# Layer 0 of a two-layer graph kernel: the selects, gathers and folds of extra rounds put at other places of the step

### What does this kernel compute?

```python
mask = adj != 0
def body(_, mrows):                       # 64 rows of the mask at a time
    vals = jnp.max(jnp.where(mrows[:, :, None], X[None, :, :], neg), axis=1)
    has_nbr = jnp.any(mrows, axis=1)
    return (None, jnp.where(has_nbr[:, None], vals, 0))
_, out = lax.scan(body, None, mask.reshape(n // CHUNK, CHUNK, n))

x = _layernorm(x + _L0_gnn_ref(x, adj), axis=-1)
x = _layernorm(x + _L1_gnn_ref(x, W, a, adj, 8192), axis=-1)   # masked attention
```

### Which lines change?

`sel_x` gets a buffer per block. The select of a block's first extra round is made at the end of the step before (at the group's first step still at its start) and has its own semaphore. TensorE gathers that round at the end of the step, as before, and waits there for the last fold from `ps_x`. VectorE folds it in the following step, between the first and the second pair fold. Rounds after the first are selected and folded there too, and TensorE gathers them in the following step, behind both pairs and ahead of `ranks`. A group is given free after its last folds, in the next group's first step. The chunk's last step does its own folds and further rounds itself.

```diff
-        sel_x = sb0("sel_x", [P, CHUNK], BF16)
+        sel_x = sb0("sel_x", [P, BLOCKS, CHUNK], BF16)
...
+            def gather_first(g, k):
+                nth = pe.snap(firsts, min_val=1, max_val=MAX_SLOTS)
+                kept = pe.snap(slots, min_val=1, max_val=MAX_SLOTS)
+                pe.wait_ge(x_first, nth)
+                pe.wait_ge(x_maxed, kept)
+                carry(pe)
+                gather(ps_x[:, :], g * BLOCKS + k, sel_x[:, k, :]).then_inc(x_gathered, 1)
+                pe.reg_add(firsts, firsts, 1)
+                pe.reg_add(slots, slots, 1)
+
+            def gather_more(more, g, k):
+                with pe.If(more > 1):
+                    rounds = rounds_of(pe, more)
+                    with pe.Fori(1, rounds):
+                        nth = pe.snap(laters, min_val=1, max_val=MAX_SLOTS)
+                        pe.wait_ge(x_sel, nth)
+                        carry(pe)
+                        gather(ps_x[:, :], g * BLOCKS + k, sel_x[:, k, :]).then_inc(x_gathered, 1)
+                        pe.reg_add(laters, laters, 1)
+                        pe.reg_add(slots, slots, 1)
...
                             last.then_inc(pair_done[p], 1)
+                        if j > 0:
+                            gather_more(*late)
                         ranks(b + 2 * BLOCKS, ga, k)
...
                         with pe.If(more > 0):
-                            rounds = rounds_of(pe, more)
-                            base = pe.snap(slots, min_val=0, max_val=MAX_SLOTS)
-                            with pe.Fori(0, rounds) as e:
-                                gather_extra(base + e, g * BLOCKS + k)
-                            pe.reg_add(slots, slots, rounds)
+                            gather_first(g, k)
+                        late = (more, g, k)
+                        if j == CU - 1:
+                            gather_more(*late)
...
+            def select_first(slot, q):
+                dve.tensor_scalar(sel_x[:, q, :], code[:, slot, q, :], cap_k[:, PICKS:PICKS + 1], 128.0 - PICKS,
+                                  ALU.min, ALU.is_equal).then_inc(x_first, 1)
...
+            def keep_extras(more, slot, q, b):
+                with dve.If(more > 0):
+                    rounds = rounds_of(dve, more)
+                    base = dve.snap(slots, min_val=1, max_val=MAX_SLOTS)
+                    keep_extra(base, b)
+                    with dve.If(rounds > 1):
+                        with dve.Fori(1, rounds) as e:
+                            dve.tensor_scalar(sel_x[:, q, :], code[:, slot, q, :],
+                                              cap_k[:, bass.ds(e + PICKS, 1)], code_k[:, bass.ds(e + PICKS, 1)],
+                                              ALU.min, ALU.is_equal).then_inc(x_sel, 1)
+                            keep_extra(base + e, b)
+                    dve.reg_add(slots, slots, rounds)
...
-                        more = more_of(dve, word, k)
-                        with dve.If(more > 0):
-                            select_extra(three_apart[g], k, 0)
+                        if k == 0:
+                            more = more_of(dve, word, 0)
+                            with dve.If(more > 0):
+                                select_first(three_apart[g], 0)
                         keep_pair(b, j, c, 0)
+                        if j > 0:
+                            keep_extras(*late, b)
+                            if k == 0:
+                                dve.sem_inc(groups_done, 1)
...
                         keep_solo(b, j, c)
-                        with dve.If(more > 0):
-                            rounds = rounds_of(dve, more)
-                            base = dve.snap(slots, min_val=0, max_val=MAX_SLOTS)
-                            keep_extra(base, b)
-                            with dve.If(rounds > 1):
-                                with dve.Fori(1, rounds) as e:
-                                    select_extra(three_apart[g], k, e)
-                                    keep_extra(base + e, b)
-                            dve.reg_add(slots, slots, rounds)
-                    dve.sem_inc(groups_done, 1)
+                        late = (more, three_apart[g], k)
+                        if j == CU - 1:
+                            keep_extras(*late, b)
+                            dve.sem_inc(groups_done, 1)
+                        if k + 1 < PICKS:
+                            more = more_of(dve, word, k + 1)
+                            with dve.If(more > 0):
+                                select_first(three_apart[g], k + 1)
```

### Where does the old version spend its time?

The page is one execution under the profiler, slowest core; times in us unless marked ns, Lnnn a source line. Parts: engine busy times, 40 slices in busy tenths (PEclk is TensorE's granted clock), DMA queues, the critical chain, the costliest instruction groups (busy, mean ns, idle before and its releaser), DMA issues.

```text
span 7526.0 us, 124310 instructions
## 1 busy us (share of the span) xinstructions
PE 5897.0 (78%) x34171; PEld 3541.0 (47%) x34583; DVE 6182.6 (82%) x7168; ACT 4948.5 (66%) x7899; POOL 18.9 (0%) x35
## 2 busy tenths in 40 slices
PE   0499998998898989998999898854477767677766
PEld 0144443443444444444444344422476766677766
DVE  0688887888888988988898888853799998989897
ACT  0577675776666766766677666632577777777776
POOL 1000000000000000000000000000000000000000
PEclk9999999999999999999999999976788889888888
DMA  0233332332333333333333233310221122121221
GB/s 28 65 95 95 90 92 72 93 93 80 90 90 88 95 85 88 97 91 88 90 95 94 81 90 86 89 35 14 84 61 61 61 61 63 59 64 59 64 61 59
DMA packets 310996, 573.54 MB, mean 76 GB/s; under 512 B 34956, under 2 KB 168800, under 8 KB 310128
## 3 DMA queue, kind: packets, MB, share of 16 engines
q1 hardware_dynamic: 310256, 565.24, 26.4%
HBM read 422.60 MB, written 141.43 MB: 75 GB/s over the span
## 4 chain that ended last, share of the span: by engine, by line
PE 35%; DVE 29%; issue 24%; ACT 4%; DVEq 4%; SPq 3%; DMA 1%; ACTq 0%; another core or an unknown queue 0%
PE ps L621 25%; DVE best L791 7%; DVE wts L906 4%; PE ps L710 3%; DVE best L799 3%; DVE wts L941 3%; SPq L275 2%; DVE sel_all L780 2%; DVE best L809 2%; DVE wts L911 2%; PE ps L702 2%; ACT pen L517 2%; ACT wts L511 2%; PE ps L603 2%; PE ps L612 1%
## 5 line engine op out<-in xcount | busy, mean ns | idle before, releaser
L621 PE MATMUL ps<-sel_all,parts 128*128 128x512 bf16 x15312 | 3782.0, 385 | 215.9 <-DVE best L791 173.4
L791 DVE TENSOR_TENSOR best<-best,ps 128x1024 f32<-128x1024 f32 x2048 | 2472.8, 1214 | 369.8 <-issue 199.5
L621 PEld LDWEIGHTS ps<-sel_all,parts 128*128 128x128 bf16 x15600 | 1474.8, 99 | 1924.8 <-issue 219.0
L426 ACT ACTIVATE code<-ps 128x512 bf16<-128x512 f32 x1050 | 623.6, 594 | 1107.5 <-PE ps L612 1010.9
L702 PE MATMUL ps<-identf,wts 128*128 128x128 f32 x4096 | 593.0, 295 | 672.9 <-DVE wts L941 671.4
L710 PE MATMUL ps<-hid,wT 128*128 128x128 f32 x8192 | 1062.0, 289 | 1.8 <-ACT wT L531 0.9
L710 PEld LDWEIGHTS ps<-hid,wT 128*128 128x128 f32 x8192 | 1029.5, 206 | 6.1 <-ACT wT L531 5.6
L421 ACT ACTIVATE adj_t<-ps 128x512 bf16<-128x512 bf16 x1050 | 613.8, 585 | 366.6 <-PE ps L603 366.6
L702 PEld LDWEIGHTS ps<-identf,wts 128*128 128x128 f32 x4096 | 505.1, 153 | 713.6 <-DVE wts L941 608.3
L409 ACT ACTIVATE adj_b<-adj_i 128x635 bf16<-128x635 int32 x844 | 615.1, 729 | 179.5 <-DMA adj_i<-in_adj 169.7
L780 DVE TENSOR_SCALAR sel_all<-code,cap_k 128x2560 bf16<-128x2560 bf16 x833 | 732.0, 879 | 0.0
(11 more groups left out here) (136 smaller groups left out, 2874.7 us busy)
## 6 DMA issues: line engine op xcount, KB each, us to landing
adj_i<-in_adj SPq DMA_DIRECT2D x848, 317.5 KB, 3.3
pen_scratch<-pen_o SPq DMA_DIRECT2D x844, 158.8 KB, 3.3
pen<-pen_scratch SPq DMA_DIRECT2D x256, 512.0 KB, 3.8
x_all<-in_x SPq DMA_DIRECT2D x13, 317.5 KB
m_x<-in_x SPq DMA_DIRECT2D x16, 256.0 KB, 2.6
dcol<-d_scratch SPq DMA_DIRECT2D x1, 4096.0 KB, 11.9
out_x<-x_all SPq DMA_DIRECT2D x4, 1024.0 KB, 7.5
counts<-code SPq DMA_DIRECT2D x209, 5.0 KB
```

The costliest lines, as they stand in the source:

```text
L621: last = pe.matmul(dst, parts[:, part, blk, :], picked, start=(part == 0), stop=(part == 2))
L791: dve.tensor_tensor(acc, acc, got, ALU.max).then_inc(pair_kept[p], 1)
```

### How long did it take before?

| | |
|---|---|
| median of 3 runs | 7538.55 us (7532.34 to 7539.68) |
| profiled execution | 7527.65 us, span 7526.0 us |
| TensorE matmul busy | 5897.0 us, 78% |
| VectorE busy | 6182.6 us, 82% |
| ScalarE busy | 4948.5 us, 66% |
| ps<-sel_all matmuls, L621 | 3782.0 us, x15312 |
| pair folds, L791 | 2472.8 us, x2048 |

### Did it help?

The edit saved 1.5% of the run time.

The changed kernel takes 7419.86 us, the median of four runs (7417.36 to 7426.0), against 7538.43 us: 118.6 us less, a ratio of 0.9846 with an interval of 0.9828 to 0.9863. All of it lies in layer 0. From the first to the last solo fold, layer 0 took 4647.4 us in the trace before and 4532.0 us in the trace after, 115.4 us less.

What follows compares the result with a forecast made beforehand. TensorE and VectorE were taken to bound the kernel together where the change acts. 50 + 30 + 25 = 105 us less than 7538.55 gave 7433.55, say 7435 us, 8 times in 10 between 7330 and 7545 us.

Steps and rivals of the forecast that it cites:

- the term of 50 us: Extra fold at its step's end: one step later its 81.5 us wait for the gather nearly goes, 50 us less.
- that of 25 us: TensorE's 185.2 us of waits for further rounds: about 1 us of each covered by pair 1's gather, 25 us less.
- The register work behind the fold: Ahead of the next pair fold: less register and branch work, 30 of 193.6 us of "issue" won.
- The way to the other side: Fold between pair folds releases second pair later, TensorE stalls: 0.3 us per round, about 96 us, 7635 us; slower 0.17.

### Why was the prediction right on the time and wrong on two of its terms?

The forecast was 7435 us, 105 us less, and 7419.86 us came, 118.6 us less. The direction and the size held; of the three terms that made up the 105 us, one fell, one was right in its sum though nearly all of it came at one place, and one was less than half of what came. That the total came so near is luck in part: the term of 50 us gave some 8 us, that of 25 us gave 55, and 27 us came in steps that the sum did not count with.

**The main cause: the rounds after a block's first hold TensorE up for less long, and its clock falls less often.** Only 49 of 1040 blocks have two or more extra rounds, but the steps behind them won 55.2 of the 115.4 us that layer 0 won, the largest part of it. With these blocks' folds and further rounds alone moved, the same steps won 52.3 us; with the folds of single rounds alone moved, 10.1 us. TensorE's wait for the selects of extra rounds fell from 185.2 to 131.5 us. In a block looked at it fell from 3.10 to 1.91 us, because the second pair is now gathered while VectorE folds the first, and VectorE's folds of the second pair and the solo block no longer stand inside the wait. After the 3.10 us the next matmuls ran at half the clock: three of them took 1.46 us and not 0.81. In layer 0 the half clock was granted for 266 us before and 130 us after.

Whether the low clock, and not VectorE's chain, can carry much of this was tried alone: 16 matmuls of no use ahead of each such wait, with the order of work unchanged, brought 69.3 us, 60.9 us of layer 0's gain in these same steps. How the 55.2 us divide between the shorter wait and the clock was not measured. Scaled by the half-clock time in these steps (205 us before, 17 us with those matmuls, 77 us with the change), the clock would be some 40 us of it, an estimate.

The Trainium skill, "TensorE: Matmul & The Clock Gate", section "What's actually happening", tells of the two levels, 1.2 GHz after idling and 2.4 GHz under load; the traces agree, with grants of 0.5 and 1 and nothing between.

The prediction counted 25 us for these rounds: about 1 us less of each wait, where 0.8 us was measured, and part of that lost again at the second pair's fold. What the clock loses after the wait it put at nothing. That term was undersized, not wrong in kind.

**The step that failed: the extra fold's wait for its gather.** The prediction took the 81.5 us that the extra folds waited for TensorE to be the waits of first rounds, which one step of delay would remove, and counted 50 us. 73.3 us are still there. The waits were 67 before and 67 after, and 67 is the number of rounds after a block's first: each of these is gathered right after its select, in either order. The folds of the 254 first rounds had not waited at all: in the trace before, none of them has idle time of VectorE ahead of it.

**The register work behind the fold: about the right sum, by another way.** The prediction expected less register and branch work behind the extra fold and counted 30 of the 193.6 us there. The 193.6 us did go from ahead of the pair folds, but 98.7 us of waiting behind the extra fold came up ahead of the next select. The steps after a single round won 33.1 us, 31.2 us of it at the 40 group starts alone, so that the sum agrees is luck. At a group start the fold had stood ahead of VectorE's read of the word that holds the next group's round counts, and the engine waits for its own fold before it goes on, so the read was fully exposed. With only that read put ahead of the fold, in the old order, the kernel took 7494.44 us, about 40 us less, with 33.3 us won at these 40 group starts in its trace, and the gap at one of them fell from 2.01 to 1.18 us. In the second to fourth step of a group the gap did shrink (1.15 to 0.65 us in one step), but the step won only 0.15 us on average: the fold now waits for the pair fold ahead of it and no longer overlaps. In the fifth step 0.38 us were lost: the fold had filled a wait of VectorE there. 119 x 0.15 and 43 x -0.38 cancel, but for 1 us. With less code behind the fold in both orders (see the next paragraph), moving the fold still made the fifth step 0.47 us longer, 5.59 and not 5.12 us.

**What the change left lying.** The larger cost of a single round was not where its fold stood but the code behind it. The count of rounds and the branch over the loop of further rounds ran behind the fold, 0.41 us in the records of one of 205 such steps. With that branch put ahead of the fold and nothing moved, the old kernel took 7435.8 us, 103 us less, 0.44 us of it in each of these steps; with it the changed kernel took 7346.75 us. This also explains why each half of the change, built with such code, beat the whole: 7348.1 us with only the blocks of several rounds moved, 7394.85 us with only the single folds moved.

**The way to the other side** was that the second pair would be released later and TensorE stall where extra steps follow each other. The cost is real but small: TensorE's matmuls waited 173.4 us for pair folds before and 167.6 us after, though its weight loads waited 332.4 and not 201.4 us; and of the steps after a single round only the group's fifth got longer, 43 steps by 16.4 us in all.

**What stays open.** 27.1 us of the gain lie in steps that follow no extra round, 14.5 us of them at group starts. For these 14.5 us the traces point at a branch. Of these group starts, 107 have no extra round of their own either. There the first pair fold started on average 0.74 us after the solo fold before, and 0.63 us after it with the change, which runs its test for an extra fold behind that pair fold and no longer ahead of it. The old kernel with the branch put ahead of the single fold has one test more there: the pair fold started 0.86 us after the solo fold, and the step took 3.93 us; it took 3.80 us in the kernel before and 3.70 us with the change. No run takes that one test away alone. The cause of the other 12.6 us is not shown; the kernels that make the first select a step ahead won 20.0 to 32.9 us in steps after no extra round, the others at most 3.2 us.

### What carries over to other kernels?

When one engine waits for its own result before it goes on, what its sequencer does behind that wait is exposed, as the 0.41 us in a step here were: put the branch, the counts and the register reads ahead of the instruction that is awaited, before moving the work itself. Count the waits of a row and look for a number that matches, as 67 did here, before you decide which instructions they belong to. A wait of TensorE costs its own length and, where the granted clock falls in it, the slow matmuls after it, so work put into the wait can pay though nothing reads it: 69.3 us here.

### What did the runs show of the hardware?

In one block of the old kernel TensorE idled 3.10 us and its next matmuls ran at half the clock (0.83 granted over 10 us). In the same block it idled 1.91 us with the change, and 1.36 us with matmuls put into the wait, and the full clock stayed (1.00 granted).

In VectorE's records of the step looked at, a compare-and-branch is 0.06 us long, but the next register instruction starts 0.20 us after its start; the count of rounds takes 0.21 us until the branch starts, a simple register instruction 0.08 us. The Trainium skill, "Advanced Engine Details and Errata", section "Control Flow Timing", gives about 108 ns for a compare-and-branch. The trace has 0.20 us from start to next start, so the two behind this fold are 0.4 us, and here the measurement decides.

Reading one word from SBUF into a register of VectorE took 0.30 us for the load, and with the register work that goes with it 0.83 us of the gap between the extra fold and the next pair fold.
